# A language-model tower on one core: tokens transposed before they are split, and the next sequence's first key products moved behind this one's last attention outputs

## The chip, the cores and the metric

One core of a Trainium2 chip. The metric is device microseconds (us) of one launch that handles all 32 sequences. Before the change three runs took 1658.76, 1659.24 and 1661.75 us; the median is 1659.24 us. TensorE is PE here, VectorE DVE, ScalarE ACT, GpSimd POOL, SyncE SP; PEld is PE's weight load.

## The reference, cut to what matters

Per sequence of 512 tokens (B = 32 of them), everything in float32:

```
h      = (table[ids] (512 x 64)) @ up.T                     # 192 wide
xn     = layernorm(h)
Q,K,V  = xn @ Wq, xn @ Wk, xn @ Wv                          # 6 heads, 128 / 128 / 64 wide
Q,K    = xpos(Q, +1), xpos(K, -1)
out    = (Q K^T * 128**-0.5 * decay_mask) V
g      = groupnorm of out per head over channels and time
h2     = h + (g * silu(xn @ Wg)) @ Wo
y      = h2 + (gelu(layernorm(h2) @ fc1.T) @ fc2.T)         # the first 6 tokens take a routed path
```

The attention is computed in four chunks of 128 tokens: inside a chunk by masked scores, across chunks by a state, the running sum of K^T V of the chunks before.

## The kernel before, in words

The five engines run five instruction streams written out by hand. Each has a `body(i, has_back, has_next)` that runs once per sequence: body 0 and body 31 are written out, bodies 1 to 30 are a hardware loop. Inside body i an engine works on three sequences: the attention of i, the feed-forward layer of i-1 (`b`, guarded by `has_back`) and the embedding, layernorm and first projections of i+1 (`has_next`). Between engines there are only semaphores. An engine executes its stream strictly in the written order, so the order in `body` is the schedule.

PSUM has six ring banks. The table `JOBS` lists every product of PE that goes to the ring in PE's order, as (name of the semaphore that tells that the bank is read out, index, count per sequence, sequence BACK/0/NEXT, bank). `take` waits, before a product is written into a bank, until the job before it in that bank has been read by ACT or DVE. The two other banks (`hb`) hold the residual stream: `residual`, `out_project` and `second_layer` accumulate there.

Some steps, with the lines of the profile, which the change touches. Matmuls against the projections use a split of the tokens in two float32r parts, a high and a low one, stacked on 128 partitions (64 rows each):

- `split_embeddings` (DVE, L1162 and L1164) makes high and low of the 128 x 256 embeddings; `turn_embeddings` (PE, L803) turns them with four 128x128 transposes; `emb_evac` (ACT, L590) copies the bank to `emb_t`; `gram_products` (PE, L818) and `statistics_ln1` (DVE) follow. `normalise_embeddings` (DVE, L1199, then the same split), `turn_norm` (PE, L825, four transposes) and `norm_evac` (ACT, L603) make `norm_t`, from which `project` (L852 to L857), `project_v` (L863, L864) and `project_gate` (L870, L871) are computed.
- keys and queries: `project`, `swap_halves` (ACT, L649, L650, queries only), `rotary` (DVE, L1218, L1220 for keys, L1224, L1225 for queries), `rotate` (POOL, L540).
- keys: `turn_keys` (PE, L889), `keys_evac` (ACT, L640), `scores` (PE, L920), `mask` (DVE, L1256). State: `key_values` (PE, L901), `state_sums` (DVE), `turn_states` (PE, L910), `state_evac` (ACT). `outputs` (PE, L932, L936) needs mask and state.
- `key_values` and `outputs` use weights of 64 columns, two products side by side in the two column halves of the array; all other products of the loop use 128 columns.
- after `outputs`: `att_evac` (ACT, L666), `channel_statistics` (DVE, L1263 to L1267), `gn_moments` (PE, L944), `head_moments` (DVE), `rsqrt_gn` (POOL, L527), `head_factors` (DVE, L1285 to L1289), `gn_apply` (ACT, L670), `gating` (DVE, L1301), `out_project` (PE, L951), `statistics_ln2` (DVE, L1178).
- `gather` (POOL, L513) issues the four indirect DMAs for the next sequence's embeddings.

PE's order before, at the end and the beginning of a body: ... outputs(i, 2), second_layer(b, 3), gn_moments(i, 2), project_v(i+1, 0), project_v(i+1, 1), out_project, residual(i, 1), out_project; then in the next body project_v(2), project_v(3), project(1, 0), turn_keys(0), project(1, 1), project_gate(0), key_values(0), scores(0, 0), ...

Of the kernel before, what the change touches and what calls it, by code (L numbers as in the profile page):

```python
# [8 lines left out]
H, DK, DV = 6, 128, 64  # L9
# [27 lines left out]
    ("v_ready", 2, 4, 0, 1),  # L37
    ("v_ready", 3, 4, 0, 5),
    ("rotary_products", 4, 12, 0, 0),
    ("k_t_ready", 0, 6, 0, 4),  # L40
    ("k_t_ready", 1, 6, 0, 3),
    ("rotary_products", 5, 12, 0, 5),
    ("gate_ready", 0, 3, 0, 2),
    ("state_sums", 2, 9, 0, 4),
    ("probs_ready", 0, 6, 0, 3),
    ("probs_ready", 1, 6, 0, 1),
    ("state_ready", 0, 3, 0, 0),
    ("x2_t_ready", 0, 2, BACK, 2),
    ("x2_t_ready", 1, 2, BACK, 5),
    ("rotary_products", 6, 12, 0, 4),  # L50
    ("rotary_products", 7, 12, 0, 1),
    ("rotary_products", 8, 12, 0, 0),
    ("att_ready", 0, 3, 0, 3),
    ("state_sums", 5, 9, 0, 2),
    ("hidden_ready", 0, 6, BACK, 5),
    ("hidden_ready", 1, 6, BACK, 4),
    ("gate_ready", 1, 3, 0, 5),
    ("k_t_ready", 2, 6, 0, 1),
    ("k_t_ready", 3, 6, 0, 0),
    ("hidden_ready", 2, 6, BACK, 4),  # L60
    ("rotary_products", 9, 12, 0, 3),
    ("state_ready", 1, 3, 0, 2),
    ("hidden_ready", 3, 6, BACK, 1),
    ("gn_steps", 0, 18, 0, 0),
    ("hidden_ready", 4, 6, BACK, 2),
    ("emb_t_ready", 0, 1, NEXT, 4),
    ("probs_ready", 2, 6, 0, 1),
    ("probs_ready", 3, 6, 0, 5),
    ("ln1_steps", 0, 4, NEXT, 3),
    ("gate_ready", 2, 3, 0, 0),  # L70
    ("rotary_products", 10, 12, 0, 4),
    ("rotary_products", 11, 12, 0, 1),
    ("state_sums", 8, 9, 0, 3),
    ("att_ready", 1, 3, 0, 5),
    ("hidden_ready", 5, 6, BACK, 2),
    ("gn_steps", 6, 18, 0, 5),
    ("norm_t_ready", 0, 1, NEXT, 2),
    ("k_t_ready", 4, 6, 0, 1),
    ("k_t_ready", 5, 6, 0, 0),
    ("rotary_products", 0, 12, NEXT, 4),  # L80
    ("rotary_products", 1, 12, NEXT, 5),
    ("probs_ready", 4, 6, 0, 1),
    ("rotary_products", 2, 12, NEXT, 2),
    ("state_ready", 2, 3, 0, 3),
    ("probs_ready", 5, 6, 0, 0),
    ("rotary_products", 3, 12, NEXT, 4),
    ("att_ready", 2, 3, 0, 0),
    ("gn_steps", 12, 18, 0, 3),
    ("v_ready", 0, 4, NEXT, 0),
    ("v_ready", 1, 4, NEXT, 3),  # L90
# [35 lines left out]
def build(nc, a):  # L126
# [4 lines left out]
    with ExitStack() as ctx:  # L131
# [3 lines left out]
        def sem(name):  # L135
# [28 lines left out]
        emb_split = sb("emb_split", [P, NT, 2 * R], f32r)  # L164
        emb_norm = sb("emb_norm", [P, NT, R])
        norm_split = sb("norm_split", [P, NT, 2 * R], f32r)
# [12 lines left out]
        v = sb("v", [P, NT, VC])  # L179
        gate = sb("gate", [P, NP, T])  # L180
# [54 lines left out]
        s_embsplit = sem("embedding_split")  # L235
# [5 lines left out]
        s_normsplit = sem("norm_split_ready")  # L241
# [8 lines left out]
        s_v = sem("v_ready")  # L250
        s_tanh = sem("gate_tanh")
# [47 lines left out]
            ("emb_t_ready", 0), ("ln1_steps", 0), ("norm_t_ready", 0))}]  # L299
# [16 lines left out]
        def bank_of(name, index):  # L316
            return bank[home(name, index)]

# [187 lines left out]
        def _(pool):  # L506
# [35 lines left out]
            def body(i, has_back, has_next):  # L542
                b = i - 1
                if has_back:
                    rsqrt_ln2(b)
                if has_next:
                    pool.wait_ge(s_ln1, 4 * (i + 1))
                    gather(i + 1)
                rotate(i, 1, 0)
                rotate(i, 1, 1)  # L550
                rotate(i, 1, 2)
                rotate(i, 1, 3)
                rotate(i, 2, 0)
                rsqrt_gn(i, 0)
                rotate(i, 2, 1)
                if has_next:
                    rsqrt_ln1(i + 1)
                rsqrt_gn(i, 1)
                rotate(i, 2, 2)
# [24 lines left out]
        def _(act):  # L584
            def emb_evac(b):

                if later(b):
                    act.wait_ge(s_keep, b)
                act.wait_ge(s_embT, b + 1)
                nc.scalar.activation(emb_t[:, :], bank_of("emb_t_ready", 0)[:, :], ACT.Copy).then_inc(s_embt, 1)  # L590

            def keep_embeddings(i):
                if later(i):
                    act.wait_ge(s_hres, 2 * i)
                act.wait_ge(s_embt, i + 1)
                nc.scalar.activation(emb_keep[:, :], emb_t[:, :].bitcast(fp32), ACT.Copy).then_inc(s_keep, 1)

            def norm_evac(b):
                if later(b):
                    act.wait_ge(s_gproj, NP * b)  # L600
                    act.wait_ge(s_proj, NE * NP * b)
                act.wait_ge(s_normT, b + 1)
                nc.scalar.activation(norm_t[:, :], bank_of("norm_t_ready", 0)[:, :], ACT.Copy).then_inc(s_normt, 1)  # L603
# [14 lines left out]
            def v_evac(i, t):  # L618
                act.wait_ge(s_vproj, NT * i + t + 1)
                if t == 0 and later(i):  # L620
                    act.wait_ge(s_o, NP * i)
                nc.scalar.activation(v[:, t, :], bank_of("v_ready", t)[:, 0:VC], ACT.Copy).then_inc(s_v, 1)
# [80 lines left out]
            def body(i, has_back, has_next):  # L703
                b = i - 1
                keep_embeddings(i)
                if has_back:
                    h2_class_rows(b)
                v_evac(i, 2)
                v_evac(i, 3)
                keys_evac(i, 0)  # L710
                gate_tanh(i, 0)
                if has_back:
                    x2_norm(b)
# [3 lines left out]
                swap_halves(i, 1, 0)  # L717
                swap_halves(i, 1, 1)
# [3 lines left out]
                att_evac(i, 0)  # L722
                keys_evac(i, 1)
                if has_back:
                    gelu(b, 2)
                state_evac(i, 1)
                if has_back:
                    gelu(b, 3)
                gate_tanh(i, 1)
# [4 lines left out]
                gn_apply(i, 0)  # L734
                swap_halves(i, 2, 0)
                swap_halves(i, 2, 1)
# [813 lines left out]
```

## Time and profile before

| | |
|---|---|
| median of 3 runs | 1659.24 us |
| profiled execution | 1665.59 us |
| its span, first to last instruction | 1663.8 us, mean granted clock 0.991 |
| PE busy | 1612.9 us (97%) |
| PEld busy | 1447.0 us (87%) |
| DVE busy | 1386.4 us (83%) |
| ACT busy | 891.2 us (54%) |
| POOL busy | 755.1 us (45%) |

Busy times are sums of instruction spans. Matmuls are pipelined, so that a block of equal matmuls is best measured from its first start to the first start of the block behind it; a duration printed in a row includes the latency of the last matmul. A float32 matmul appears as two records (x12 for six products), a transpose and a float32r matmul as one.

### The profile page before, as it was taken

Reading aid. Unit: us, or ns where it says so; the run is one execution under the profiler, and the core shown is the slowest. Engines: PE = TensorE matmul, PEld = TensorE weight load, DVE = VectorE, ACT = ScalarE, POOL = GpSimd, SP = SyncE. Lnnn points to the kernel's source line nnn. Section 1 sums busy time; section 2 is a strip of 40 time slices with the busy share of each in tenths; the row PEclk is TensorE's granted clock in tenths of the full one; section 3 lists DMA queues with packets and bytes.
Section 4 is the critical chain, followed back from the end, with each engine's and each line's share of the span. In section 5 each row is a group of like instructions: output and inputs, shape, how many; then the busy total and the mean of one; then the engine's idle time right before and its main releaser. Section 6 shows DMA issues by size and latency. Waiting matters only on the chain.

```text
span 1663.8 us, 38381 instructions
## 1 busy us (share of the span) xinstructions
PE 1612.9 (97%) x12676; PEld 1447.0 (87%) x12676; DVE 1386.4 (83%) x3105; ACT 891.2 (54%) x1618; POOL 755.1 (45%) x678
## 2 busy tenths in 40 slices
PE   6789999999999999999999999999999999999988
PEld 3689998988999898899889889998989898988977
DVE  2888888888888888888898888889888887888852
ACT  3455555655555565555555555555555554555533
POOL 1544444445444544554454455445445534445410
PEclk9899999999999999999999999999999999999989
DMA  8000000000000000000000000000000000000052
GB/s 224 4 5 13 13 10 12 8 8 13 13 13 10 8 13 8 13 13 13 10 8 13 8 13 13 13 10 8 13 8 13 13 10 7 13 8 13 10 154 58
DMA packets 45092, 34.40 MB, mean 21 GB/s; under 512 B 10320, under 2 KB 40976, under 8 KB 44880
## 3 DMA queue, kind: packets, MB, share of 16 engines
q1 hardware_dynamic: 40976, 29.94, 6.5%
q0 software_dynamic: 4096, 4.20, 1.4%
q8 instruction: 12, 0.20, 0.0%
q14 instruction: 8, 0.07, 0.0%
HBM read 21.24 MB, written 12.88 MB: 21 GB/s over the span
## 4 chain that ended last, share of the span: by engine, by line
PE 59%; DVE 27%; issue 7%; ACT 5%; POOL 1%; DMA 1%; DVEq 0%; ACTq 0%; POOLq 0%
PE ring L972 8%; PE ring L920 7%; PE resid L951 7%; DVE rot_s L1225 5%; PE ring L974 5%; PE ring L889 3%; PE ring L901 3%; DVE rot_c L1224 3%; DVE gn_st L1263 2%; DVE gn_ma L1287 2%; ACT rot_s L650 2%; PE ring L932 2%; DVE probs L1256 2%; DVE rot_s L1220 2%; PE ring L852 2%
## 5 line engine op out<-in xcount | busy, mean ns | idle before, releaser
L540 POOL TENSOR_TENSOR q_t<-rot_c,rot_s 128x512 f32<-128x512 f32 x192 | 244.5, 1281 | 106.8 <-DVE rot_s L1225 106.8
L540 POOL TENSOR_TENSOR kr<-rot_c,rot_s 128x512 f32<-128x512 f32 x192 | 256.5, 1352 | 79.3 <-DVE rot_s L1220 73.7
L984 PE MATMUL resid<-fc,hid 128*128 128x192 f32 x1536 | 277.8, 330 | 0.0
L984 PEld LDWEIGHTS resid<-fc,hid 128*128 128x128 f32 x1536 | 250.9, 190 | 10.7 <-issue 5.3
L700 ACT ACTIVATE hid<-ring,fc_b 128x512 f32<-128x512 f32 x192 | 132.0, 688 | 140.6 <-PE ring L974 140.6
L527 POOL TENSOR_TENSOR gn_rstd<-gn_ve,neg_half 128x1 f32<-128x1 f32 x96 | 52.8, 550 | 337.9 <-DVE gn_ve L1278 337.9
L920 PE MATMUL ring<-q_t,k_t 128*128 128x128 f32 x1536 | 197.4, 279 | 0.4 <-ACT k_t L640 0.4
L920 PEld LDWEIGHTS ring<-q_t,k_t 128*128 128x128 f32 x1536 | 183.5, 193 | 6.2 <-issue 5.5
L972 PE MATMUL ring<-x_t,fc_hi 128*128 128x512 f32 x576 | 181.8, 424 | 1.4 <-DVE x_t L1315 1.4
L1225 DVE TENSOR_TENSOR rot_s<-rot_s,sin_q 128x512 f32<-128x512 f32 x192 | 182.6, 951 | 0.0
L1218 DVE TENSOR_TENSOR rot_c<-ring,cos_k 128x512 f32<-128x512 f32 x192 | 131.5, 685 | 19.0 <-PE ring L853 17.2
L1224 DVE TENSOR_TENSOR rot_c<-ring,cos_q 128x512 f32<-128x512 f32 x192 | 130.7, 681 | 18.5 <-ACT rot_s L650 18.5
L513 POOL DMA_INDIRECT emb<-in_table,ids x128 | 123.4, 964 | 39.9 <-issue 28.6
L932 PE MATMUL ring<-probs,v 128*64 128x128 f32 x1536 | 136.2, 277 | 1.6 <-DVE probs L1256 1.6
L951 PE MATMUL resid<-wo,att 128*128 128x192 f32 x768 | 136.7, 328 | 0.0
L649 ACT ACTIVATE rot_s<-ring 64x512 f32<-64x512 f32 x192 | 114.2, 595 | 40.5 <-PE ring L857 32.6
L1220 DVE TENSOR_TENSOR rot_s<-ring,sin_k 128x512 f32<-128x512 f32 x192 | 130.1, 678 | 0.0
L951 PEld LDWEIGHTS resid<-wo,att 128*128 128x128 f32 x768 | 125.9, 191 | 0.0
L1256 DVE TENSOR_TENSOR probs<-ring,causal 128x512 f32<-128x512 f32 x192 | 123.0, 681 | 1.2 <-PE ring L920 1.0
L974 PE MATMUL ring<-x_t,fc_lo 128*128 128x512 f32 x384 | 120.7, 396 | 0.0
L972 PEld LDWEIGHTS ring<-x_t,fc_hi 128*128 128x128 f32 x576 | 98.1, 192 | 24.5 <-issue 10.8
L640 ACT ACTIVATE k_t<-ring 128x512 f32<-128x512 f32 x192 | 104.3, 600 | 21.4 <-PE ring L889 21.4
(157 smaller groups left out, 3490.8 us busy)
## 6 DMA issues: line engine op xcount, KB each, us to landing
out<-res SPq DMA_DIRECT2D x32, 192.0 KB, 2.0
out<-res SPq DMA_DIRECT2D x32, 96.0 KB
out<-res SPq DMA_DIRECT2D x32, 91.5 KB
emb<-in_table,ids POOLq DMA_INDIRECT x128, 2.5
sin_q<-in_sin_t SPq DMA_DIRECT2D x6, 256.0 KB, 7.4
sin_k<-in_sin_t SPq DMA_DIRECT2D x3, 512.0 KB, 6.8
sin_k<-in_ain_t SPq DMA_DIRECT2D x4, 384.0 KB, 5.1
sin_q<-in_ain_t SPq DMA_DIRECT2D x4, 384.0 KB, 6.7
```

What stands on the lines that cost most here:

```text
L540: nc.gpsimd.tensor_tensor(o, rot_c[:, n % 3, :], rot_s[:, n % 3, :], ALU.add).then_inc(s_rot, 1)
L700: nc.scalar.activation(hid[:, m, :], back_bank(b, "hidden_ready", m)[:, :], ACT.Gelu, bias=fc1_b[:, m:m + 1])\
L920: last = mm(o[:, at], k_t[:, p % 2, j, at], q_t[:, p, j, at], start=True, stop=True)
L932: last = mm(o[j * DV:(j + 1) * DV, at], v[:, c, h * DV:(h + 1) * DV], probs[:, p % 2, j, at], start=True, stop=c == 0)
L951: last = mm(hb[t // 2][:, (t % 2) * D:(t % 2 + 1) * D], att[:, m, t * P:(t + 1) * P], wo[:, m, :], start=False, stop=m == NP - 1, skip_gro ...
L972: mm(o[:, :], fc1_hi[:, c, at], x2_t[:, c, :], start=c == 0, stop=False)
L974: last = mm(o[:, :], fc1_lo[:, c, at], x2_t[:, c, :], start=False, stop=c == 1)
L984: last = mm(hb[t // 2][:, (t % 2) * D:(t % 2 + 1) * D], hid[:, m, t * P:(t + 1) * P], fc2[:, m, :], start=False, stop=m == NF - 1, skip_gr ...
L1220: V.tensor_tensor(rot_s[:, n % 3, :].rearrange("p (g s d) -> p g s d", g=4, s=2), x[:, :, ::-1, :], sin, ALU.mult).then_inc(s_rotm, 1)
L1224: V.tensor_tensor(rot_c[:, n % 3, :], src[:, :], cos_q[:, p, e - 2, :], ALU.mult)
L1225: V.tensor_tensor(rot_s[:, n % 3, :], rot_s[:, n % 3, :], sin_q[:, p, e - 2, :], ALU.mult)\
L1256: V.tensor_tensor(probs[:, p % 2, j, :].rearrange("p (c t) -> p c t", c=NT), bank_of("probs_ready", 2 * p + j)[:, :].rearrange("p (c t) -> ...
```

## The change

- The split in two parts moves behind the transposes. Two plain 128x128 transposes of the float32 embeddings (two tiles of 64 columns each) take the place of four; ACT's evacuation, in two instructions of 64x256, makes the high parts, and DVE (`low_parts`) subtracts them from the bank and writes the low parts to the other 64 partitions. The same for the normalised embeddings.
- All four `project_v` of the next sequence, `key_values(i+1, 0)` and `project(i+1, 1, 0)` are issued in body i. Since V's last pair of heads is still read by `outputs(i, 2)`, `v_evac` writes it into a buffer of its own (`v_last`), and `v_last_pair`, a new 128x512 copy on ACT, brings it home at the head of the next body.
- POOL issues the gather behind two rotations instead of ahead of them.
- `JOBS` (order and banks) and the orders of PE, ACT, DVE and POOL are new.

```diff
+    ("att_ready", 2, 3, 0, 5),
+    ("state_sums", 2, 9, NEXT, 3),
+    ("gn_steps", 12, 18, 0, 4),
+    ("rotary_products", 4, 12, NEXT, 5),
...
@@ POOL body
                 if has_back:
                     rsqrt_ln2(b)
+                rotate(i, 1, 0)
+                rotate(i, 1, 1)
                 if has_next:
                     pool.wait_ge(s_ln1, 4 * (i + 1))
                     gather(i + 1)
-                rotate(i, 1, 0)
-                rotate(i, 1, 1)
...
@@ ACT
-                nc.scalar.activation(emb_t[:, :], bank_of("emb_t_ready", 0)[:, :], ACT.Copy).then_inc(s_embt, 1)
+                for odd in range(2):
+                    nc.scalar.activation(tiles(emb_t[half(odd), :], odd), two(bank_of("emb_t_ready", 1)[half(odd), :]), ACT.Copy)\
+                        .then_inc(s_embhi, 1)
...
+                src, last = bank_of("v_ready", t), VC - 2 * DV
+                nc.scalar.activation(v[:, t, 0:last], src[:, 0:last], ACT.Copy)
+                nc.scalar.activation(v_last[:, t, :], src[:, last:VC], ACT.Copy).then_inc(s_v, 1)
+
+            def v_last_pair(i):
+                act.wait_ge(s_v, NT * (i + 1))
                 if later(i):
                     act.wait_ge(s_o, NP * i)
+                nc.scalar.activation(v[:, :, VC - 2 * DV:VC], v_last[:, :, :], ACT.Copy).then_inc(s_vlast, 1)
...
@@ ACT body
+                swap_halves(i, 2, 0)
+                gn_apply(i, 0)
+                att_evac(i, 1)
+                swap_halves(i, 2, 1)
                 if has_back:
                     gelu(b, 4)
                     gelu(b, 5)
...
+                if has_next:
+                    v_evac(i + 1, 1)
                     swap_halves(i + 1, 0, 1)
+                    v_evac(i + 1, 2)
+                    v_evac(i + 1, 3)
                 att_evac(i, 2)
...
@@ PE
-                for t in range(NT):
-                    last = nc.tensor.transpose(o[:, t * P:(t + 1) * P], emb_split[:, t, :].bitcast(fp32), ident[:, :])
+                for u in range(2):
+                    last = nc.tensor.transpose(o[:, u * P:(u + 1) * P], emb[:, u * P:(u + 1) * P], ident[:, :])
...
@@ PE body, head
-                project_v(i, 2)
-                project_v(i, 3)
-                project(i, 1, 0)
                 turn_keys(i, 0)
+                project_gate(i, 0)
                 project(i, 1, 1)
-                project_gate(i, 0)
-                key_values(i, 0)
                 scores(i, 0, 0)
+                project(i, 1, 2)
+                project(i, 1, 3)
                 scores(i, 0, 1)
                 turn_states(i, 0)
+                project(i, 2, 0)
                 if has_back:
                     turn_x2(b)
...
                 outputs(i, 0)
                 key_values(i, 1)
...
@@ PE body, middle
+                outputs(i, 1)
                 key_values(i, 2)
...
@@ PE body, end
+                residual(i, 0)
+                if has_next:
+                    project_v(i + 1, 2, NEXT)
+                    project_v(i + 1, 3, NEXT)
                 outputs(i, 2)
+                if has_next:
+                    key_values(i + 1, 0, NEXT)
                 if has_back:
                     second_layer(b, 3)
                 gn_moments(i, 2)
-                if has_next:
-                    project_v(i + 1, 0, NEXT)
-                    project_v(i + 1, 1, NEXT)
                 out_project(i, 0, (0, 1))
+                out_project(i, 1, (0, 1))
+                if has_next:
+                    project(i + 1, 1, 0, NEXT)
                 residual(i, 1)
...
@@ DVE
+            def low_parts(x, high, odd, source):
+
+                return V.tensor_tensor(tiles(x[half(1 - odd), :], odd), two(source[half(odd), :]),
+                                       tiles(high[half(odd), :], odd), ALU.subtract)
+
+            def low_embeddings(b):
+                for odd in range(2):
+                    dve.wait_ge(s_embhi, 2 * b + odd + 1)
+                    low_parts(emb_t, emb_t.bitcast(fp32), odd, bank_of("emb_t_ready", 1)).then_inc(s_embt, 1)
...
@@ DVE body, head
+                gate_product(i, 0)
                 rotary(i, 1, 1)
-                state_sums(i, 0)
-                gate_product(i, 0)
                 mask(i, 0)
...
@@ DVE body, middle
                 head_moments(i, 0)
-                gate_product(i, 1)
+                if has_next:
+                    low_embeddings(i + 1)
+                mask(i, 1)
                 head_factors(i, 0)
-                mask(i, 1)
+                gating(i, 0)
                 if has_next:
                     statistics_ln1(i + 1)
+                state_sums(i, 2)
+                channel_statistics(i, 1)
+                if has_next:
+                    normalise_embeddings(i + 1)
                 rotary(i, 2, 2)
...
                 gating(i, 2)
+                if has_next:
+                    state_sums(i + 1, 0)
```

## Rows read from the trace of the kernel before

**Rows 1.** Cores view, then the page's busy times of each engine.
```profile
core 0: 1663.8 us, clock 0.991
...
PE 1612.9 (97%) x12676; PEld 1447.0 (87%) x12676; DVE 1386.4 (83%) x3105; ACT 891.2 (54%) x1618; POOL 755.1 (45%) x678
```

**Rows 2.** One line's view, L603, window 150 to 1350 us: durations, first and last start.
```profile
L603 ACT ACTIVATE norm_t<-ring x25: 598/599/601, 178.9 to 1348.0; 128x512 fp32r<-128x512 f32 x25
```

**Rows 3.** Windows view: busy of PE, PEld, DVE, ACT, POOL; clock.
```profile
711.00:759.70 48.70, 48.47 (x389) 43.82 (x388) 42.63 (x96) 27.15 (x49) 23.58 (x21) 1.00 0.04 11
```

**Rows 4.** Timeline of PE, transposes: start, us, line, count.
```profile
702.06 0.60 PE L803 MATMUL ring<-ident,emb_split 128*128 128x128 f32 x4
702.50 1.95 PE L920 MATMUL ring<-q_t,k_t 128*128 128x128 f32 x16
...
713.95 0.60 PE L825 MATMUL ring<-ident,norm_split 128*128 128x128 f32 x4
714.38 1.04 PE L889 MATMUL ring<-ident,kr 128*128 128x128 f32 x8
715.37 0.38 PE L852 MATMUL ring<-w_hi,norm_t 128*128 128x256 f32 x1
715.59 0.29 PE L853 MATMUL ring<-w_lo,norm_t 128*128 128x256 f32 x1
```

**Rows 5.** Timeline of PE: blocks of 64-column weights and their neighbours.
```profile
706.22 0.88 PE L901 MATMUL ring<-kr,v 128*64 128x128 f32 x12
706.93 0.61 PE L932 MATMUL ring<-probs,v 128*64 128x128 f32 x8
...
734.19 0.40 PE L871 MATMUL ring<-norm_t,w_lo 128*128 128x512 f32 x1
734.51 0.88 PE L901 MATMUL ring<-kr,v 128*64 128x128 f32 x12
735.32 2.05 PE L920 MATMUL ring<-q_t,k_t 128*128 128x128 f32 x16
...
741.27 0.39 PE L936 MATMUL ring<-q_t,state 128*64 128x128 f32 x4
741.72 0.88 PE L901 MATMUL ring<-kr,v 128*64 128x128 f32 x12
```

**Rows 6.** Timeline of POOL: last gather DMA, then two rotations.
```profile
738.09 0.95 POOL L513 DMA_INDIRECT emb<-in_table,ids  x1 [0.30 <-issue]
739.06 2.52 POOL L540 TENSOR_TENSOR kr<-rot_c,rot_s 128x512 f32<-128x512 f32 x2
```

**Rows 7.** Timeline of PEld, the weight load of the last moments.
```profile
726.00 0.30 PEld L944 LDWEIGHTS ring<-gn_mv,head_mean 128*128 128x128 f32 x2 [0.47 <-DVE gn_mv L1267]
```

**Rows 8.** Timeline of ACT: the transposed tokens, V, the scaling.
```profile
714.64 0.60 ACT L603 ACTIVATE norm_t<-ring 128x512 fp32r<-128x512 f32 x1 [3.93 <-PE ring L825]
...
726.88 0.90 ACT L622 ACTIVATE v<-ring 128x384 f32<-128x384 f32 x2 [2.56 <-PE ring L864]
...
752.86 0.81 ACT L670 ACTIVATE att<-att,gn_c,gn_a 128x512 f32<-128x512 f32 x1 [0.27 <-DVE gn_c L1289]
```

**Rows 9.** Timeline of DVE: a split, the head and the end of a body.
```profile
730.99 1.28 DVE L1178 BATCH_NORM_STATS2 ln_st<-resid 128x6 f32<-128x192 f32 x4 [1.50 <-PE resid L951]
...
733.03 0.69 DVE L1218 TENSOR_TENSOR rot_c<-ring,cos_k 128x512 f32<-128x512 f32 x1
733.64 0.68 DVE L1220 TENSOR_TENSOR rot_s<-ring,sin_k 128x512 f32<-128x512 f32 x1
...
749.63 0.43 DVE L1164 TENSOR_TENSOR emb_split<-emb,emb_split 128x256 fp32r<-128x256 f32 x1
```

**Rows 10.** Groups by line and form: small ACT copies and DVE's casts.
```profile
L789 ACT ACTIVATE cos_q<-ring,q_t 128x64 f32<-128x64 f32 x18 | 5.7, 315 | 10.1 <-PE ring L1136 9.4
L1162 DVE CAST norm_split<-emb_norm 128x256 fp32r<-128x256 f32 x32 | 9.4, 293 | 1.2
```

**Rows 11.** View of one DVE line, L1225: durations min/median/max in ns.
```profile
L1225 DVE TENSOR_TENSOR rot_s<-rot_s,sin_q x192: 672/684/1655, 44.9 to 1591.7; 128x512 f32<-128x512 f32 x192
```

More of the change, by code:

```diff
@@ L79 @@
[L79 to L90, printed above, removed]
+    ("rotary_products", 6, 12, 0, 2),
+    ("rotary_products", 7, 12, 0, 5),
@@ L317, in bank_of, with half, tiles, two @@
             return bank[home(name, index)]
+        def half(odd):
+            return slice(odd * R, (odd + 1) * R)
+        def tiles(x, odd):
+            return x.rearrange("p (u o t) -> p o u t", o=2, t=P)[:, odd, :, :]
+        def two(x):
+            return x[:, 0:2 * P].rearrange("p (u t) -> p u t", u=2)
         def back_bank(b, name, index):
@@ L601, in norm_evac @@
                     act.wait_ge(s_proj, NE * NP * b)
+                    act.wait_ge(s_vproj, NT * b)
                 act.wait_ge(s_normT, b + 1)
-                nc.scalar.activation(norm_t[:, :], bank_of("norm_t_ready", 0)[:, :], ACT.Copy).then_inc(s_normt, 1)
+                for odd in range(2):
+                    nc.scalar.activation(tiles(norm_t[half(odd), :], odd), two(bank_of("norm_t_ready", 1)[half(odd), :]), ACT.Copy)\
+                        .then_inc(s_normhi, 1)
             def table_evac(q):
@@ L705, in body @@
                 keep_embeddings(i)
[L706 to L709, printed above, removed]
+                v_last_pair(i)
                 keys_evac(i, 0)
@@ L762, in _ @@
                 swap_halves(0, 0, j)
-            v_evac(0, 0)
-            v_evac(0, 1)
+            for t in range(NT):
+                v_evac(0, t)
             act.wait_ge(s_const, N_CONST)
@@ L821, in turn_norm @@
             def turn_norm(b):
-                pe.wait_ge(s_normsplit, 2 * (b + 1))
-                o = take(pe, b - 1, "norm_t_ready", 0)
-                for t in range(NT):
-                    last = nc.tensor.transpose(o[:, t * P:(t + 1) * P], norm_split[:, t, :].bitcast(fp32), ident[:, :])
+                pe.wait_ge(s_ln1, 4 * (b + 1))
+                o = take(pe, b - 1, "norm_t_ready", 1)
+                rows = emb_norm[:, :, :].rearrange("p t r -> p (t r)")
+                for u in range(2):
+                    last = nc.tensor.transpose(o[:, u * P:(u + 1) * P], rows[:, u * P:(u + 1) * P], ident[:, :])
                 last.then_inc(s_normT, 1)
@@ L1035, in body @@
                     second_layer(b, 0)
+                if has_next:
+                    turn_norm(i + 1)
                 gn_moments(i, 1)
@@ L1100, in _ @@
                 project(0, 0, e, NEXT)
-            project_v(0, 0, NEXT)
-            project_v(0, 1, NEXT)
+            for t in range(NT):
+                project_v(0, t, NEXT)
+            key_values(0, 0, NEXT)
+            project(0, 1, 0, NEXT)
             pe.wait_ge(s_const, N_CONST)
```

212 lines of the change are left out of this document (105 added, 107 removed).

## The prediction

> **What bounds the kernel now.** I read the cores view and the page's busy times first: one core, clock 0.991, PE busy 97%, DVE 83%, ACT 54%, POOL 45% [rows 1]. So PE is the first suspect. The view of a line that runs once per sequence gives the period: 24 periods from 178.9 to 1348.0 us, 48.71 us each [rows 2], and 31 such periods make 1510 of the 1664 us. In one of them PE is busy 48.47 us at full clock, DVE 42.63, ACT 27.15, POOL 23.58 [rows 3]. A busy PE row hides stalls, because the latency of a pipelined matmul covers the gap behind it, so I went through PE's timeline and compared the distance between the first starts of neighbouring blocks with what equal blocks take. Four kinds of excess stand out.
>
> - *Column halves.* `key_values` and `outputs` use 64-column weights. Twelve records of `key_values` take 0.65 us. From the start of L871 (734.19) to the start of L901 (734.51) are 0.32 us where a 512-column product takes 0.23: 0.09 to enter. From 734.51 + 0.65 to L920 at 735.32 are 0.16 us, and the 16 records behind it take 2.05 where the same 16 take 1.95 at 702.50: 0.26 to leave [rows 4, 5]. So a stretch of 64-column work costs 0.35 us beside its products. Before there are four stretches: `outputs(2)`; `key_values(0)`; `outputs(0)` with `key_values(1)`; `key_values(2)` with `outputs(1)`.
> - *A late POOL.* `key_values(1)` follows `outputs(0)` in one stretch, yet L901 starts at 741.72, 0.45 us behind the last block of L936, which needs 0.22: 0.23 lost. POOL's rotations of the keys run from 739.06 to 741.58, right behind the last gather DMA at 738.09 [rows 5, 6].
> - *Moments of the last pair.* PEld stands idle 0.47 us ahead of L944 for DVE's `gn_mv` [rows 7].
> - *Tokens.* ACT's `norm_t` copy ends at 715.24; turn_keys (8 x 0.109 from 714.38) ends at 715.25, L852 starts at 715.37 and its next product 0.22 later instead of 0.12: 0.2 us lost [rows 4, 8].
>
> The last three make 0.9 us of waiting per period, and each stretch saved would give 0.35 us more.
>
> **The change, part by part (PE, per sequence).**
>
> 1. *Transposes.* Four take 0.44 us (702.06 to 702.50; 713.95 to 714.38) [rows 4]. Two instead of four, twice: -0.44 us.
> 2. *Stretches.* After: `outputs(0)`+`key_values(1)`; `outputs(1)`+`key_values(2)`; `outputs(2)`+`key_values(0)` of the next. Three for four: -0.35. What a seam between `outputs` and `key_values` costs by itself is not plain. The seam in the other order (L901 at 706.22, L932 at 706.93, 0.71 for 0.65 of work) costs 0.05; the one in this order costs 0.23 but has POOL late in it [rows 5, 6]. I take 0.0 with 0.23 as the upper end. By the Trainium skill (TensorEngine Tiling (Array Packing), Key Properties) it is a change of the tiling mode, "not just tile", that drains the engine; by it the seam costs nothing, by the row alone it would cost 0.23 three times.
> 3. *Gather behind the rotations (1,0), (1,1).* `key_values(1)` no longer waits: -0.23. What is late instead: the gather (four DMAs, about 1.2 us each) now stands ahead of `rotate(1,2)`; I have it end near 11.2 us after the body's first PE product, so that (1,2) and (1,3) are ready at 13.7, and `scores(1,0)` asks at 16.8. Before, (1,2) started at about 10.9. Covered.
> 4. *Moments.* Between `outputs(2)` and `gn_moments(2)` stand now 0.65 us of `key_values` more. The DVE chain there (ACT copy 0.6, statistics 1.25) is the same: the 0.47 go, with 0.2 us of slack.
> 5. *Tokens.* Between `turn_norm` and the first use of `norm_t` were 0.87 us of turn_keys; now `gn_moments(1)` and six products of `second_layer` (12 x 0.162 = 1.95) stand there. ACT's two 64x256 copies (each between the 315 ns of a 64-element copy and 599 ns [rows 8, 10]; I take 0.35) and DVE's two low parts (0.35 to 0.43 each by L1164 [rows 9]) end about 1.4 us behind the transposes: -0.2.
> 6. *Moved products* (two `project_v`, `key_values(0)`, `project(1,0)`, two of them past `out_project`) cost the same where they go: 0.
>
> Sum: 0.44 + 0.35 + 0.23 + 0.47 + 0.20 = 1.69 us, and PE's floor is 48.71 - 1.69 = 47.0 us.
>
> *Other engines.* DVE: removed two casts and two subtractions (0.29 + 0.43 each pair [rows 9, 10], 1.3 by their distance), added four low parts of about 0.35: 0 (bounds -0.2, +0.4). ACT: four V copies of 0.45 become pairs of 256 and 128 elements, about 0.68 (bounds 0.5 and 0.9); four of them, the 0.6 us `v_last_pair` and the split copies add 1.7 us to 27.15: 29 of 47, no bound. Its order can be late, though.
>
> *What the new order asks of DVE and ACT.* I laid PE's blocks in a row with the distances of the trace, X being the start of `turn_keys(i,0)`, and let DVE, ACT and POOL follow in their order (a 512-element DVE operation each 0.6 us, [rows 9]). The thin places:
> - `project(2,0)` at X+4.85 needs bank 0, free when `rotary(1,1)` ends: statistics 1.7, rotary 1.2, shift and gate 0.75, rotary 1.2: X+4.9. Late by 0.1.
> - `outputs(0)` at X+6.2 needs both masks: X+6.15. Even.
> - `project(i+1,0,1)` at X+29.5 needs bank 4 from `rotary(2,3)`: X+29.1, or 29.5 with one long L1225. Then `rotary(i+1,0,0)` ends at 31.25 to 31.5 where `scores(2,0)` asks for its bank at 31.3. Late by 0 to 0.3.
> - `key_values(i+1,0)` at X+39.0 needs all four V copies. The last two stand on ACT behind `swap_halves(i+1,0,1)`, which waits for `project(0,3)` (X+36.2): X+39.0 to 39.2. Late by 0 to 0.3.
> - `gating(0)` stands directly behind `head_factors(0)`: DVE waits for ACT's scaling, 0.81 us and two hand-overs [rows 8], 0.9 us; before, mask and layernorm lay in between. `normalise_embeddings` then ends at X+25.95, `turn_norm` asks at X+26.3. Covered by 0.35.
> - `out_project` of the last pair: gating ends at X+45.35, asked at 45.6. Covered by 0.2.
>
> New waits add up to 0.1 to 0.7; I take 0.4 (five places within 0.2 us of the edge). Net 1.69 - 0.4 = 1.3 us a period.
>
> *In total.* The 30 bodies of the loop: 39 us; body 0 and 31 and the set-up, which lack neighbours and are not bound like that: 1. So 1665.6 (profiled; span 1663.8 [rows 1]) becomes 1625.6, and the median, 6.4 us lower, 1659.2 - 40 = 1619.
>
> **The rivals.**
>
> - *Everything covered* (0.22): the slack holds, new waits under 0.15. 1.55 to 1.75 x 30: 1605 to 1612, 1607. For it: every wait has its bank freed within 0.2 us of need. Against: six such places in one period.
> - *DVE is late in the second half* (0.20). L1225 takes 684 ns at the median but up to 1655 [rows 11], in the cases where POOL works beside it. A long one costs 0.7 us and DVE's slack in X+17 to X+32 is 0.35. The 0.9 us pause at `gating(0)` uses up what was there. New waits of 1.0 to 1.2: net 0.6 us, 1641 (1632 to 1652). The Trainium skill (SBUF — State Buffer, Who interferes with whom) has a DVE instruction with two SBUF inputs and a GpSimd one that reads SBUF exclude each other for a whole instruction; the doubled L1225 agrees, and the new low parts, with one input in PSUM, would be free of it.
> - *Slower* (0.09). One chain, DVE-POOL-DVE, takes the period over: gather ahead of `rotate(1,2)` delays `rotary(2,1)` (three buffers), it delays `gating(0)` with its 0.9, and that `turn_norm`. It decides once it is later than PE by 1.69 us; each further long L1225 is 0.7. With three: 3 x 0.7 + 0.9 - 0.35 = 2.65 lost, net +0.95, x 30: 1688. Against: DVE's work is 42.6 of 47 us.
> - *The seams cost, little is won* (0.06): 0.23 at three seams, where one paid it before, +0.69; POOL's and half of the other waits were the seams' own, so that 0.44 + 0.35 + 0.33 - 0.69 - 0.4 is left: nothing. 1659.
>
> The forecast has 0.43 (1612 to 1630).
>
> **How the numbers follow.** Time 1619. The slower end, the seams and part of the late DVE stay outside: range 1604 to 1643. Measurement tells about 0.2% (3.3 us) from nothing. Faster: 0.43 + 0.22 + 0.20 and a little of the seams, 0.86; same 0.05; slower 0.09.
>
> **What would show it.** The period of the `norm_t` copy at 47.4 us, 47.0 in the first rival, 48.1 in the second. Two records each for the transposes, 0.22 us. L901 within 0.03 us of its place behind L936, all three times: if 0.23 remains, seams cost. No idle ahead of L944 for `gn_mv`; no 0.22 behind the first product on `norm_t`. On DVE a 0.9 us pause ahead of L1301. Waits of PE that I don't list, or of more than 0.4 us at one place, make it wrong, as does a longer stretch at half clock.

## The result, and the profile after

The changed kernel takes 1652.12 us (median of 10 runs, 1651.04 to 1657.47), the kernel before 1659.66 (10 runs, 1658.63 to 1665.84): ratio 0.9949, 95% interval 0.9934 to 0.9964. It is faster by 0.5%, 7.5 us, where 40 us were forecast. The profiled executions are 1665.59 and 1653.06 us.

Cores view and page of the changed kernel, then one line's view (L617 runs twice per sequence, x50 are 25 sequences) and a window of one period:

```profile
core 0: 1651.2 us, clock 0.990
...
PE 1597.1 (97%) x12548; PEld 1440.4 (87%) x12548; DVE 1392.4 (84%) x3105; ACT 926.4 (56%) x1842; POOL 745.1 (45%) x678
...
L617 ACT ACTIVATE norm_t<-ring x50: 377/378/380, 174.9 to 1337.0; 64x256 fp32r<-64x256 f32 x50
...
727.90:776.30 48.40, 48.02 (x385) 43.66 (x383) 42.74 (x96) 28.28 (x56) 23.25 (x21) 1.00 0.05 11
```

Against [rows 1 to 3]: 24 periods and one copy more in (1337.0 - 174.9) us give 48.40 us, against 48.71 before and 47.4 forecast. 30 bodies x 0.31 are 9.3 us, so the loop holds the whole result; the spans of single profiled runs differ by some microseconds more. DVE's work is unchanged (42.74 for 42.63), ACT's is 1.1 us more.

PE's timeline of the changed kernel, at the transposes, at two seams between `outputs` (L962) and `key_values` (L927), and at `turn_keys(1)` (L913):

```profile
719.56 0.39 PE L962 MATMUL ring<-q_t,state 128*64 128x128 f32 x4
719.77 0.83 PE L927 MATMUL ring<-kr,v 128*64 128x128 f32 x12
720.53 2.22 PE L1010 MATMUL resid<-fc,hid 128*128 128x192 f32 x12
722.78 0.38 PE L970 MATMUL ring<-gn_mv,head_mean 128*128 128x2 f32 x2
...
735.76 0.39 PE L962 MATMUL ring<-q_t,state 128*64 128x128 f32 x4
735.98 0.82 PE L927 MATMUL ring<-kr,v 128*64 128x128 f32 x12
...
739.98 0.60 PE L913 MATMUL ring<-ident,kr 128*128 128x128 f32 x4
740.89 0.66 PE L913 MATMUL ring<-ident,kr 128*128 128x128 f32 x4 [0.31 <-DVE rot_s L1261]
...
745.09 0.38 PE L826 MATMUL ring<-ident,emb 128*128 128x128 f32 x2
745.31 0.28 PE L970 MATMUL ring<-gn_mv,head_mean 128*128 128x2 f32 x2
```

Two transposes take 0.22 us (745.09 to 745.31), as expected. `key_values` starts 0.21 and 0.22 us behind the last block of L962, that is, without any loss; so a seam is free, and the 0.23 us of [rows 5] were POOL's. But the second half of `turn_keys(1)` starts 0.91 us behind the first, where 0.44 is its work. PE waits there for DVE's L1261. And L970, the moments of the last pair, starts 2.25 us behind L1010, where 12 x 0.162 + 0.1 are work: 0.2 to 0.3 us are still lost.

Comparing in this way every block of a period with what equal blocks take (medians of 26 periods) gives the whole balance, in us:

| | before | after |
|---|---|---|
| products themselves | 46.23 | 45.79 |
| stretches of 64-column work | 4: 1.43 | 3: 1.07 |
| wait for the tokens, `key_values(1)`, moments of the last pair | 0.21, 0.26, 0.51 | 0.04, 0, 0.30 |
| `turn_keys(1)`, `scores(1)`, `hidden(4)` | 0 | 0.52, 0.16, 0.12 |
| `turn_x2`, `scores(2,0)`, `scores(0,0)`, `turn_states(1)` | 0 | 0.14, 0.12, 0.07, 0.04 |
| period | 48.71 | 48.40 |

The rest of each column are differences of some 10 ns at the changes between kinds of products. The gains are 0.44 + 0.36 + 0.17 + 0.26 + 0.21 = 1.44 us, where the forecast had 1.69; the new waits are 1.17 us, where it had 0.4. The difference is 0.27 us, and the other 0.04 of the 0.31 lie in the rest.

What DVE and POOL do at `turn_keys(1)` is in their timelines of the changed kernel. DVE first:

```profile
737.15 0.68 DVE L1261 TENSOR_TENSOR rot_s<-rot_s,sin_q 128x512 f32<-128x512 f32 x1
...
739.20 1.63 DVE L1261 TENSOR_TENSOR rot_s<-rot_s,sin_q 128x512 f32<-128x512 f32 x1
...
768.29 1.38 DVE L1261 TENSOR_TENSOR rot_s<-rot_s,sin_q 128x512 f32<-128x512 f32 x1
769.60 0.68 DVE L1299 BATCH_NORM_STATS2 gn_st<-att 128x6 f32<-128x512 f32 x1
```

and POOL:

```profile
738.98 1.30 POOL L550 TENSOR_TENSOR q_t<-rot_c,rot_s 128x512 f32<-128x512 f32 x1
...
767.85 1.28 POOL L550 TENSOR_TENSOR q_t<-rot_c,rot_s 128x512 f32<-128x512 f32 x1 [0.63 <-DVE rot_s L1261]
```

The multiplication of `rotary(1,3)`, two inputs in SBUF, is issued at 739.20, 0.22 us behind the start of POOL's addition for rotation (1,2), and ends at 740.83; POOL's ends at 740.28, 0.55 before: 1.63 us is about the 1.08 that POOL had left and 0.55 more. The same instruction 2 us earlier took 0.68. POOL's addition stands at 738.98 because four gather DMAs, the last from 738.01, are ahead of it: the gather moved it into DVE's way. PE's `turn_keys(1)` needs the bank that this multiplication's instruction pair frees.

The held multiplication itself is not new. In the kernel before, the same one, then right behind that of (1,2), met POOL's addition as well; DVE, POOL and PE there:

```profile
742.67 1.39 DVE L1225 TENSOR_TENSOR rot_s<-rot_s,sin_q 128x512 f32<-128x512 f32 x1
```

```profile
742.23 1.28 POOL L540 TENSOR_TENSOR q_t<-rot_c,rot_s 128x512 f32<-128x512 f32 x1 [0.64 <-DVE rot_s L1225]
```

```profile
745.40 1.03 PE L889 MATMUL ring<-ident,kr 128*128 128x128 f32 x8
```

It ended at 744.06, 1.34 us before `turn_keys(1)` (745.40) asked for its bank, and cost PE nothing. In the changed kernel the second half of `turn_keys(1)` asks at 739.98 + 0.44 = 740.42, and the multiplication ends at 740.83: the room is gone.

At 768.29 of the changed kernel a multiplication is held again, and the statistics behind it (769.60) start 0.6 us after ACT's copy has ended (768.98). That one took 1.38 us in the kernel before too, where the moments waited already.

### The profile page after: what moved, and what is told of

The parts are those of the page before. It is cut to its first block, busy times and chain, and to the rows that moved or that the text cites. A ratio compares the mean times of both kernels' runs of the same rounds, so it can differ in the third digit from the quotient of the medians.

```text
span 1651.2 us, 38528 instructions
## 1 busy us (share of the span) xinstructions
PE 1597.1 (97%) x12548; PEld 1440.4 (87%) x12548; DVE 1392.4 (84%) x3105; ACT 926.4 (56%) x1842; POOL 745.1 (45%) x678
## 4 chain that ended last, share of the span: by engine, by line
PE 87%; DVE 8%; issue 2%; POOL 1%; DMA 1%; ACT 1%; DVEq 0%; POOLq 0%; ACTq 0%
PE resid L1010 16%; PE ring L946 11%; PE resid L977 8%; PE ring L998 6%; PE ring L958 6%; PE ring L913 5%; DVE rot_s L1261 4%; PE ring L927 4%; PE ring L962 4%; PE ring L1000 4%; PE ring L876 3%; PE ring L877 3%; PE ring L881 3%; PE ring L880 3%; PE ring L988 2%
## 5 line engine op out<-in xcount | busy, mean ns | idle before, releaser
L1010 PE MATMUL resid<-fc,hid 128*128 128x192 f32 x1536 | 278.7, 330 | 0.0
L1010 PEld LDWEIGHTS resid<-fc,hid 128*128 128x128 f32 x1536 | 248.8, 190 | 8.0 <-issue 5.3
L946 PE MATMUL ring<-q_t,k_t 128*128 128x128 f32 x1536 | 207.1, 282 | 1.3 <-ACT k_t L664 0.3
L664 ACT ACTIVATE k_t<-ring 128x512 f32<-128x512 f32 x192 | 108.3, 599 | 168.4 <-PE ring L913 168.4
L946 PEld LDWEIGHTS ring<-q_t,k_t 128*128 128x128 f32 x1536 | 188.3, 193 | 15.3 <-DVE rot_s L1256 8.7
L1261 DVE TENSOR_TENSOR rot_s<-rot_s,sin_q 128x512 f32<-128x512 f32 x192 | 199.2, 1038 | 0.0
L998 PE MATMUL ring<-x_t,fc_hi 128*128 128x512 f32 x576 | 176.5, 415 | 1.4 <-DVE x_t L1351 1.4
L1292 DVE TENSOR_TENSOR probs<-ring,causal 128x512 f32<-128x512 f32 x192 | 126.9, 688 | 16.5 <-PE ring L946 15.2
L673 ACT ACTIVATE rot_s<-ring 64x512 f32<-64x512 f32 x192 | 114.3, 595 | 16.8 <-PE ring L881 12.2
L913 PE MATMUL ring<-ident,kr 128*128 128x128 f32 x768 | 107.7, 277 | 11.2 <-DVE rot_s L1261 10.4
```

The source lines that it names most:

```text
L913: last = nc.tensor.transpose(o[:, t * P:(t + 1) * P], kr[:, p, t, j, :], ident[:, :])
L946: last = mm(o[:, at], k_t[:, p % 2, j, at], q_t[:, p, j, at], start=True, stop=True)
L998: mm(o[:, :], fc1_hi[:, c, at], x2_t[:, c, :], start=c == 0, stop=False)
L1010: last = mm(hb[t // 2][:, (t % 2) * D:(t % 2 + 1) * D], hid[:, m, t * P:(t + 1) * P], fc2[:, m, :], start=False, stop=m == NF - 1, skip_gr ...
L1261: V.tensor_tensor(rot_s[:, n % 3, :], rot_s[:, n % 3, :], sin_q[:, p, e - 2, :], ALU.mult)\
```

## The experiments

My theory from here on: the new waits come from multiplications of DVE with two SBUF inputs that POOL's additions hold. Rivals: PE or ACT bring them, or DVE is simply too full, or the seams and stretches were mis-priced. Periods are taken from traces, as above.

**Cover the wait.** `e1_gate2_first` (with the `JOBS` table to match):

```diff
                 turn_states(i, 1)
                 project_gate(i, 1)
-                turn_keys(i, 1)
                 project_gate(i, 2)
+                turn_keys(i, 1)
```

> The changed kernel with project_gate(i, 2) issued ahead of turn_keys(i, 1) on PE. My theory: in the changed kernel turn_keys(1) waits 0.52 us per sequence for the bank of rotary(1,3), whose last multiplication takes 1.63 us instead of 0.68 because POOL's rotation (1,2), pushed back by the gather, runs beside it. Another 0.46 us product ahead covers it: the wait falls to 0.1 or less, the period from 48.40 to 47.9-48.0 us, the time from 1652 to about 1639. Rival (DVE as a whole sets the pace, the place of the wait is chance): the 0.5 us turn up at the next hand-overs, period 48.3 or more, time over 1649.

Measured: 1653.03 us, ratio to before 0.9958 (0.9941 to 0.9974), period 48.40. My expectation fell. `turn_keys(1)` no longer waits, but `project_gate(2)` now waits 0.23, `hidden(2)` 0.19 and `scores(1)` 0.09 us more: 0.51 again, and the period is the changed kernel's to 0.01 us. A late instruction of DVE delays all of DVE's stream; another consumer asks for its place. That speaks for DVE's pace as the limit in this stretch, and leaves open what makes DVE late.

**Take the gather out of the way.** `e2_gather_early` (and the ids are loaded one body earlier):

```diff
                 if has_next:
                     pool.wait_ge(s_ln1, 4 * (i + 1))
                     gather(i + 1)
                 if has_back:
                     rsqrt_ln2(b)
                 rotate(i, 1, 0)
                 rotate(i, 1, 1)
-                if has_next:
-                    pool.wait_ge(s_ln1, 4 * (i + 1))
-                    gather(i + 1)
```

> The changed kernel with the gather issued at the head of POOL's body, ahead of the layernorm's power, and its ids loaded one body earlier; POOL is idle there for 5.2 us. My theory (a long L1261 behind the gather is the cause): rotation (1,2) runs right behind its multiplication, L1261 of (1,3) takes 0.7 us, the wait of turn_keys(1) disappears, period 47.8 to 48.0, time about 1638. Rival (the gather only has to be off the way of key_values(1), the length of L1261 is incidental): wait of turn_keys(1) stays near 0.5 us. Second rival: the four DMAs end late and hold rsqrt_ln2, and x2 waits: turn_x2 0.14 us becomes 0.5 or more.

Measured: 1641.09 us, ratio 0.9875 (0.9857 to 0.9894), period 47.86. The wait of `turn_keys(1)` is gone, and with it those of `scores(1)` and `hidden(4)`: 0.80 us. But `project(2,0)` now waits 0.24 us; not `turn_x2`, as the second rival had it. The timeline of DVE, the multiplication of (1,3):

```profile
734.88 0.68 DVE L1266 TENSOR_TENSOR rot_s<-rot_s,sin_q 128x512 f32<-128x512 f32 x1
```

and of POOL, whose addition (1,2) now is over when it starts:

```profile
733.59 1.30 POOL L555 TENSOR_TENSOR q_t<-rot_c,rot_s 128x512 f32<-128x512 f32 x1 [3.88 <-DVE rot_s L1266]
```

**Leave POOL's order, shorten its addition.** `e5_short_rotation` is the direct test: the gather, and all orders, as in the changed kernel. It leaves out three quarters of one of POOL's additions, so it is a probe of time and no version to use.

```diff
+                if p == 1 and e == 2 and later(i):
+                    nc.gpsimd.tensor_tensor(q_t[:, p, 0, 0:P], rot_c[:, n % 3, 0:P], rot_s[:, n % 3, 0:P], ALU.add).then_inc(s_rot, 1)
+                    return
```

> The changed kernel, in which POOL's rotation (1,2) adds only the first 128 of the 512 elements (the other elements of that query half are left as they were). Nothing else moves: the gather, its place and the order of all engines are those of the changed kernel. Theory (POOL's 1.30 us addition, begun 0.2 us before DVE's multiplication L1261 of (1,3), holds that multiplication until it ends): the multiplication takes 0.9 to 1.1 us instead of 1.63, the wait of turn_keys(1) goes from 0.52 to under 0.1 us and the period from 48.40 to 47.7-47.9, time about 1637, as with the early gather. Rival (PE or ACT bring the wait, or the early gather helped by landing the embeddings sooner): period stays at 48.3 or more.

Measured: 1628.16 us, ratio 0.9802 (0.9782 to 0.9822), period 47.59: 0.81 us shorter than the changed kernel's, and a little below the expected 47.7 to 47.9. DVE and POOL there:

```profile
729.05 0.82 DVE L1264 TENSOR_TENSOR rot_s<-rot_s,sin_q 128x512 f32<-128x512 f32 x1
```

```profile
728.84 0.47 POOL L550 TENSOR_TENSOR q_t<-rot_c,rot_s 128x128 f32<-128x128 f32 x1
```

POOL starts 0.21 us ahead of DVE, as before, and the multiplication takes 0.82 instead of 1.63 us, 0.81 us less; the period falls by the same 0.81. The three waits of the fourth row of the balance (0.52 + 0.16 + 0.12) are all gone and no other grew by over 0.02. POOL's next addition waits 0.64 us for DVE's multiplication in both kernels, so POOL's shorter work can reach PE only through DVE. So in this order one held instruction per sequence costs 30 x 0.81 = 24 us.

**The other held place.** `e9_short_last` leaves out the same part of rotations (0,1) and (0,2) of the next sequence.

```diff
+                if p == 0 and e in (1, 2) and later(i):
+                    o = kr[:, p, 2, 0, :] if e == 1 else q_t[:, p, 0, 0:P]
+                    nc.gpsimd.tensor_tensor(o, rot_c[:, n % 3, 0:P], rot_s[:, n % 3, 0:P], ALU.add).then_inc(s_rot, 1)
+                    return
```

> The changed kernel, in which POOL's rotations (0,1) and (0,2) of the next sequence add only the first 128 of the 512 elements (the others are left as they were); order and waits as in the changed kernel. Theory (the two long L1261, 1.18 and 1.38 us, of rotary(i+1,0,2) and (0,3) are held by POOL's additions and push the statistics of the last pair): both take under 1.0 us, the statistics start when ACT's copy ends, 0.55 us sooner, the 0.30 us wait of gn_moments(2) goes, period 48.40 to 48.1, time about 1643. Rival (that wait is the length of the chain ACT-DVE-PE behind outputs(2)): the wait stays at 0.2 to 0.3 and the period at 48.4.

Measured: 1643.91 us, ratio 0.9896 (0.9879 to 0.9914), period 48.11: -0.29 us, and the wait ahead of the last moments is 0. In DVE's timeline both multiplications are short and the statistics now wait for ACT:

```profile
762.52 0.68 DVE L1265 TENSOR_TENSOR rot_s<-rot_s,sin_q 128x512 f32<-128x512 f32 x1
...
763.72 0.69 DVE L1265 TENSOR_TENSOR rot_s<-rot_s,sin_q 128x512 f32<-128x512 f32 x1
764.94 0.69 DVE L1303 BATCH_NORM_STATS2 gn_st<-att 128x6 f32<-128x512 f32 x1 [0.54 <-ACT att L694]
```

With `e5`, 1.10 of the 1.47 us of waiting of the changed kernel (1.17 new, 0.30 kept) are traced to POOL's additions; the two were not run together.

**The gather where it was.** `e3_gather_ahead` takes only POOL's order back.

```diff
                 if has_back:
                     rsqrt_ln2(b)
+                if has_next:
+                    pool.wait_ge(s_ln1, 4 * (i + 1))
+                    gather(i + 1)
                 rotate(i, 1, 0)
                 rotate(i, 1, 1)
-                if has_next:
-                    pool.wait_ge(s_ln1, 4 * (i + 1))
-                    gather(i + 1)
```

> The changed kernel with only the POOL order of before: gather ahead of the rotations (1,0) and (1,1). My theory: rotation (1,1) then ends about 10.3 us behind turn_keys(0), key_values(1) is asked at 8.1: PE waits about 2.2 us there per sequence, of which the wait at turn_keys(1) may go; period 49.9 to 50.7, time 1700 to 1725. Rival (moving the gather is worth the 0.23 us that the wait of before showed): period 48.6, time 1659.

Measured: 1734.09 us, ratio 1.045 (1.0432 to 1.0467). `key_values(1)` waits 2.18 us, as worked out, and `turn_keys(1)` no longer waits. But the period is 51.37 us, over the expected range, in all but four periods (one of them 54.9), and 49.8 in those four. Something else costs 1.6 to 1.8 us; what it is, is told below under the hardware. So the place of the gather is worth 3.0 us per period to the new order and 0.26 to the old one:

**The gather alone.** `e7_gather_behind_alone` is the kernel before with the gather behind the two rotations, nothing else.

```diff
                 if has_back:
                     rsqrt_ln2(b)
-                if has_next:
-                    pool.wait_ge(s_ln1, 4 * (i + 1))
-                    gather(i + 1)
                 rotate(i, 1, 0)
                 rotate(i, 1, 1)
+                if has_next:
+                    pool.wait_ge(s_ln1, 4 * (i + 1))
+                    gather(i + 1)
```

> The kernel before with the gather alone moved behind the rotations (1,0) and (1,1). Theory: the wait of key_values(1), 0.26 us, goes; L1225 of (1,3), at 742.67 before, may be held by POOL's rotation (1,2), which ran at 742.23 and hardly moves, so nothing more is lost: period 48.71 to 48.45, time 1652. Rival: the order of POOL is worth nothing on the old order: 48.7.

Measured: 1652.53 us, ratio 0.9941 (0.9922 to 0.9961), period 48.45. As expected; this one move in POOL's order is worth as much on the old order as the whole change. The multiplication of (1,3) is held here too, at 738.99 for 1.40 us, and ends 1.2 us before `turn_keys(1)` at 741.63: with the gather behind and the multiplication held, but with the old orders of PE and DVE, nothing is lost there. So the hold needs the new orders to cost anything.

**The plain transposes alone.** `e6_plain_alone`, on the kernel before: the transposes and low parts of the change, with these orders:

```diff
+                if has_next:
+                    turn_norm(i + 1)
                 gn_moments(i, 1)
                 if has_back:
                     second_layer(b, 1)
-                if has_next:
-                    turn_norm(i + 1)
...
-                if has_next:
-                    split_embeddings(i + 1)
                 head_moments(i, 0)
                 gate_product(i, 1)
+                if has_next:
+                    low_embeddings(i + 1)
...
                 head_moments(i, 1)
+                if has_next:
+                    low_norm(i + 1)
```

> The kernel before with the plain transposes alone (two instead of four, low parts behind them, turn_norm ahead of second_layer(b, 1)), all other steps in the order of before. Theory: -0.44 us for four transposes and -0.21 for the wait for norm_t: period 48.71 to 48.1, time about 1641; if DVE's new place for the low parts is late, 48.3. Rival (transposes are not on the path, since the chain runs through DVE in the second half of a period): the saved time turns up as a longer wait ahead of gn_moments(2) and the period stays at 48.6 or more.

Measured: 1644.19 us, ratio 0.9889 (0.9868 to 0.9911), period 48.27. -0.44 us of products is there exactly, and the wait for the tokens is gone (-0.21); `key_values(2)` waits 0.30 us instead of 0, and the moments 0.12 less. That is near the expectation's 48.3 for late low parts; what `key_values(2)` waits for was not tested. This part alone is better than the whole change.

**One stretch more.** `e4_kv_late` puts a step between `outputs(i, 2)` and `key_values(i+1, 0)`.

```diff
                 outputs(i, 2)
-                if has_next:
-                    key_values(i + 1, 0, NEXT)
                 if has_back:
                     second_layer(b, 3)
+                if has_next:
+                    key_values(i + 1, 0, NEXT)
```

> The changed kernel with key_values(i+1, 0) one step later, behind second_layer(b, 3) instead of directly behind outputs(i, 2): a fourth stretch of 64-column weights. My theory: 0.35 us more to enter and leave, of which the 0.30 us wait ahead of gn_moments(2) is covered, so that the period stays at 48.40 to 48.50 and time at 1652 to 1655; in the trace L1010 behind outputs(2) starts 0.25 late and L927 0.1 late. Rival (a seam between outputs and key_values costs and a stretch does not): the period falls by 0.2 or more.

Measured: 1653.58 us, ratio 0.9961 (0.9946 to 0.9975), period 48.45, 0.045 longer. PE's timeline:

```profile
719.83 0.39 PE L962 MATMUL ring<-q_t,state 128*64 128x128 f32 x4
720.15 2.22 PE L1010 MATMUL resid<-fc,hid 128*128 128x192 f32 x12
722.29 0.88 PE L927 MATMUL ring<-kr,v 128*64 128x128 f32 x12
723.10 0.38 PE L970 MATMUL ring<-gn_mv,head_mean 128*128 128x2 f32 x2
```

L1010 starts 0.32 us behind the last block of L962, whose work is 0.22, and L927 0.10 late behind 12 x 0.162 + 0.1: the extra stretch is paid in full (0.35), and it takes up the 0.30 us that PE waited for the moments. The price of a stretch stands; the rival falls. Only its place was not as expected: L1010 starts 0.10 late, not 0.25, L927 0.10, and the other 0.15 fall behind L927.

**Repair the early gather.** `e8_shift_later`, on the early gather:

```diff
+                gate_product(i, 0)
                 if has_back:
                     shift_ln2(b)
-                gate_product(i, 0)
                 rotary(i, 1, 1)
```

> The changed kernel with the early gather, and on DVE gate_product(i, 0) ahead of shift_ln2(b). With the early gather POOL's power for the second layernorm starts 0.45 us late, DVE stands for it ahead of shift_ln2, rotary(1,1) ends late and project(2,0) waits 0.24 us for its bank. Theory: gate_product fills that time, the wait of project(2,0) falls to under 0.05, period 47.86 to 47.65. Rival: x2_norm, 0.4 us later on ACT, now holds turn_x2, whose 0.14 us grow to 0.35: period stays 47.85.

Measured: 1656.15 us, ratio 0.9965 (0.9952 to 0.9977), period 48.47: 0.6 us longer, a miss. `project(2,0)` waits 0.86 instead of 0.24. DVE and POOL:

```profile
731.57 1.03 DVE L1349 SCALAR_TENSOR_TENSOR ln_nmr<-ln_mv,ln_rstd 128x4 f32<-128x4 f32 x1
```

```profile
731.31 1.27 POOL L555 TENSOR_TENSOR kr<-rot_c,rot_s 128x512 f32<-128x512 f32 x1
```

`shift_ln2` works on four elements per partition, 0.16 us where nothing is beside it. Moved 0.6 us later it meets POOL's rotation (1,0), begun 0.26 us before, and takes 1.03. It is what is left of POOL's instruction that counts (1.01 us), not the length of DVE's. Here the theory explains its own experiment's failure, which I hadn't applied to so small an instruction.

**The gather in two parts.** `e10_split_gather`: three DMAs ahead of the power for the second layernorm, the fourth behind it, DVE as in the changed kernel.

```diff
                 if has_next:
                     pool.wait_ge(s_ln1, 4 * (i + 1))
-                    gather(i + 1)
+                    gather(i + 1, range(0, NT - 1))
                 if has_back:
                     rsqrt_ln2(b)
+                if has_next:
+                    gather(i + 1, range(NT - 1, NT))
```

> The changed kernel with the early gather, its first three DMAs ahead of the power for the second layernorm and the fourth behind it; DVE's order as in the changed kernel. Theory: the power starts on time (0.42 us earlier than with the whole gather ahead), shift_ln2 stays a short instruction because no rotation of POOL runs beside it, the wait of project(2,0), 0.24 us, goes: period 47.86 to 47.6, time about 1632. Rival: rotations (1,0) and (1,1), 0.8 us later, now meet a DVE instruction with two SBUF inputs or key_values(1), and the 0.24 us come back there.

Measured: 1628.39 us, ratio 0.9799 (0.9783 to 0.9816), period 47.61. The wait of `project(2,0)` is gone and nothing came for it. This is the period of `e5`, with the whole computation done.

**And the moments covered.** `e11_split_gather_project`, on `e10` (with `JOBS` to match):

```diff
+                if has_next:
+                    project(i + 1, 1, 0, NEXT)
                 gn_moments(i, 2)
                 out_project(i, 0, (0, 1))
                 out_project(i, 1, (0, 1))
-                if has_next:
-                    project(i + 1, 1, 0, NEXT)
```

> The same with project(i+1, 1, 0), 0.48 us, ahead of gn_moments(i, 2) instead of two steps behind it. Theory: it covers the 0.30 us wait there, but starts the moments 0.18 us later, and out_project of the last pair then waits 0.1 to 0.2 us for gating: net 0.1 to 0.2 us, period 47.45, time about 1627. Rival: the whole wait moves to out_project, period as without it, 47.6.

Measured: 1625.47 us, ratio 0.9788 (0.9775 to 0.9802), period 47.59. The 0.30 us ahead of the moments are gone, and `out_project` of the last pair waits 0.3 us for the gating instead: the rival, nearly whole. It is the fastest version measured, 35 us under the kernel before and 27 under the changed one; against `e10` the intervals overlap.

## Why the prediction was wrong

Four of the five gains held and the fifth came by less than half (1.44 us for 1.69), and the new waits were nearly three times what was taken (1.17 for 0.4). By the steps:

1. *Transposes, -0.44.* Right: 46.23 to 45.79, and the same in `e6`.
2. *Stretches, -0.35 and free seams.* Right: -0.36; three seams within 0.02 us; `e4` pays the price of a fourth stretch. By the Trainium skill (TensorEngine Tiling (Array Packing), Key Properties) a change of the tiling mode drains the engine, and one of the tile alone does not. The trace agrees: 0 to 0.02 us at the seams, 0.35 for a stretch.
3. *Gather, -0.23, "Covered".* The wait went (0.26, also in `e7`). The step that failed is the second half, "Covered": the only consumer asked for is `scores(1,0)`, at X+16.8. The bank of `rotary(1,3)`, which `turn_keys(1)` asks for at X+12.5 (740.42, X being 727.91), is not among the thin places. And the walk takes every 512-element operation of DVE at 0.6 us, where this multiplication took 1.39 in the trace before and took 1.63 now; it ended at X+12.9. At 0.6 to 0.8 us it would have ended before PE asked. The price, 0.80 us per period, is shown by `e5` and `e2`; it is 24 us of the 32 us that were missing. That it takes the new orders of PE and DVE too is shown by `e7`, which has the hold and not the wait.
4. *Moments, -0.47 "with 0.2 us of slack".* 0.21 came, of the 0.51 that the balance finds. The chain is not "ACT copy 0.6, statistics 1.25" alone: the statistics stand behind a multiplication of 1.38 us, as before the change, and the 0.30 us left are that, shown by `e9`. This term was mis-sized by 0.26 us, 8 us in all.
5. *Tokens, -0.2.* Right: 0.17. ACT's small copies take 0.378 us.
6. *New waits of 0.4.* They are 1.17, of which 0.80 is point 3. Of the listed places, `scores(2,0)` waits (0.12), and `project(2,0)`, `project(0,1)`, `key_values(i+1,0)` and the last `out_project` wait 0.04 or less. `turn_x2`, which is not listed, waits 0.14; its first bank is the one that `mask(0)` frees.

The rival "DVE is late in the second half" had the mechanism, a multiplication held by POOL, but in the wrong place (X+17 to X+32, with the pause at `gating(0)`, which is there, 0.88 us, and is covered) and at net 0.6 us instead of 0.31. The Trainium skill (SBUF — State Buffer, Who interferes with whom) states the exclusion of two such instructions. The traces agree, with 0.68 against 1.63 us and 0.16 against 1.03; the four low parts, with one input in PSUM, took 0.42 to 0.43 us each time, also beside POOL's addition. It stands in the prediction behind a rival alone; laid against the new places of POOL's instructions one by one, and with the 1.39 us of the trace in the walk's sum, it would have pointed at this place.

With the gather split and one product moved (`e11`), the same change is worth 35 us. The multiplication of (1,3) then takes 0.68 us. Two others per period are still held there (1.18 and 1.37 us); what they cost in that order was not tested.

## What to carry to other kernels

When an instruction of GpSimd or VectorE is moved, look at what runs beside it at its new place, not only at who waits for its result. In these runs a VectorE instruction with two SBUF inputs, begun while GpSimd's 1.3 us addition ran, took up to 0.95 us more, and one of four elements per partition took 0.87 us more. Such a hold may stand in the trace for nothing, as it did before this change; it is paid when a new order takes away the room behind it, so a walk through the new order has to use each instruction's own duration, not that of its kind. A wait that a late engine causes moves on when it is covered (`e1`, `e11`) and goes only when the cause goes (`e2`, `e5`, `e9`). A tight schedule is judged by every bank and buffer of each product, since one place that was left out took 0.80 of the 1.44 us gained.

## What the runs showed of the hardware

In `e3` a wait of 2.0 us cost nearly twice its length. Windows view of that kernel: busy of PE, PEld, DVE, ACT, POOL, then the granted clock, the wait first:

```profile
769.60:771.60 2.00, 0.09 (x2) 0.00 (x0) 1.58 (x3) 1.94 (x4) 1.91 (x2) 1.00 0.09 16
771.70:773.40 1.70, 1.70 (x15) 1.38 (x16) 1.06 (x4) 0.19 (x1) 1.25 (x1) 0.88 0.00 0
773.40:776.60 3.20, 3.20 (x10) 2.39 (x9) 3.18 (x6) 0.69 (x1) 1.61 (x3) 0.53 0.00 0
776.60:780.00 3.40, 3.40 (x24) 3.00 (x23) 1.61 (x4) 3.02 (x6) 0.99 (x1) 1.00 0.00 0
```

and its PE timeline, the same products behind the wait in a period where the clock fell and, above, in one where it did not:

```profile
721.85 0.88 PE L927 MATMUL ring<-kr,v 128*64 128x128 f32 x12 [1.95 <-POOL kr L550]
722.65 0.96 PE L998 MATMUL ring<-x_t,fc_hi 128*128 128x512 f32 x3
723.45 0.62 PE L1000 MATMUL ring<-x_t,fc_lo 128*128 128x512 f32 x2
...
771.64 0.88 PE L927 MATMUL ring<-kr,v 128*64 128x128 f32 x12 [1.96 <-POOL kr L550]
772.45 1.18 PE L998 MATMUL ring<-x_t,fc_hi 128*128 128x512 f32 x3
773.43 1.05 PE L1000 MATMUL ring<-x_t,fc_lo 128*128 128x512 f32 x2
```

Behind 2.0 us in which PE did next to nothing, the granted clock fell from full (2.4 GHz) to half (1.2 GHz) for about 3.4 us, and the products of that time took twice as long: 1.6 us more. It happened in all but four of the periods, with nearly the same wait (1.95 and 1.96 us in the rows) in both kinds. In the other kernels, where no wait of PE in the loop is over 0.9 us, the clock stayed full from the third to the thirtieth sequence but for at most one fall per launch.

Not expected either: an instruction of four elements per partition that takes 1.03 us (`e8`), and that PE's period follows one held instruction of DVE this closely (0.81 us for 0.81 in `e5`) while DVE is busy only 42.7 of 48.4 us.
